# V transposes three products later, first heads loaded one stage ahead, and additions one batch ahead in the embedding loop

**Profiler page.** The page is one execution under the profiler, slowest core; times in us unless marked ns, Lnnn a source line. Parts: engine busy times, 40 slices in busy tenths (PEclk is TensorE's granted clock), DMA queues, the critical chain, the costliest instruction groups (busy, mean ns, idle before and its releaser), DMA issues. The chain is left out here.

```text
span 5167.0 us, 76662 instructions
## 1 busy us (share of the span) xinstructions
PE 4170.7 (81%) x17358; PEld 1615.7 (31%) x17359; DVE 4323.4 (84%) x8540; ACT 3419.9 (66%) x3515; POOL 2031.3 (39%) x2005
## 2 busy tenths in 40 slices
PE   3376787788778888888888888888888626999999
PEld 1122111111112222222222222222222225776678
DVE  6852999999989999999999999999999885435555
ACT  2155444444479999999999999999999832111111
POOL 5000222222245555555555555555555330620045
PEclk9975555555555555555555555555555555999999
DMA  3012000000023333333333333333333315212233
GB/s 57 6 26 49 7 7 7 7 7 7 6 49 81 80 77 81 80 77 81 80 78 80 80 79 79 80 79 78 80 81 77 77 34 160 90 60 77 77 101 97
DMA packets 914558, 324.99 MB, mean 63 GB/s; under 512 B 829109, under 2 KB 900959, under 8 KB 914207
## 3 DMA queue, kind: packets, MB, share of 16 engines
q1 hardware_dynamic: 893000, 283.40, 23.1%
q0 software_dynamic: 21504, 40.93, 3.0%
HBM read 61.52 MB, written 61.36 MB: 24 GB/s over the span
## 5 line engine op out<-in xcount | busy, mean ns | idle before, releaser
L1031 PE MATMUL scp<-st 16*128 16x512 f16 x1536 | 790.2, 615 | 301.9 <-ACT a L1075 168.1
L959 POOL TENSOR_SCALAR pw<-halv 128x1024 int16<-128x1024 f16 x768 | 804.1, 1047 | 537.4 <-DVE halv L1146 326.7
L1121 DVE SCALAR_TENSOR_TENSOR ex<-rem,sc,pw 128x1024 f32<-128x1024 f32 x768 | 978.6, 1274 | 42.5 <-ACT rem L1066 38.6
L1017 PE MATMUL rem<-lev,ident 128*128 128x512 f16 x1536 | 951.3, 619 | 54.8 <-POOL halv L968 31.2
L1018 PE MATMUL rem<-halv,mident 128*128 128x512 f16 x1536 | 973.2, 634 | 0.0
L1084 ACT ACTIVATE ex<-ex,esum 128x1024 f32<-128x1024 f32 x768 | 837.9, 1144 | 0.0
L1066 ACT ACTIVATE rem<-rem,sc 128x1024 f32<-128x1024 f32 x768 | 820.0, 1077 | 20.4 <-PE rem L1018 13.3
L1097 ACT ACTIVATE rat<-ex 128x2048 uint16<-128x2048 f32 x384 | 733.8, 1911 | 19.5
L713 ACT ACTIVATE dab<-sdf 128x1024 f32<-128x1024 f32 x384 | 393.5, 1025 | 510.9 <-PE sdf L691 510.9
L968 POOL TENSOR_SCALAR halv<-lev,sc 128x1024 f16<-128x1024 f16 x384 | 459.1, 1195 | 678.6 <-PE rem L1018 446.7
L1111 DVE TENSOR_SCALAR a<-scp,sc,nbst 128x1024 int16<-128x1024 f32 x480 | 640.9, 1335 | 97.4 <-PE scp L1031 95.9
(11 more groups left out here) (277 smaller groups left out, 5554.8 us busy)
## 6 DMA issues: line engine op xcount, KB each, us to landing
xs_scr<-zero SPq DMA_DIRECT2D x17, 768.0 KB, 6.7
xr<-xs_scr SPq DMA_DIRECT2D x136, 96.0 KB, 1.9
ys_scr<-yo SPq DMA_DIRECT2D x136, 96.0 KB, 1.6
qk_scr<-qk SPq DMA_DIRECT2D x128, 48.0 KB, 1.7
st<-qk_scr SPq DMA_DIRECT2D x96, 64.0 KB, 2.0
st<-qk_scr POOLq DMA_DIRECT2D x96, 64.0 KB, 2.6
trb<-rmu SPq DMA_TRANSPOSE x384, 3.7
x_scr<-xT SPq DMA_DIRECT2D x16, 384.0 KB, 3.5
```

Source lines behind the costliest of these rows:

```text
L959: g.tensor_scalar(pw2[m][:, t, :], halv[m][:, t, :], -128.0, 128.0 * (127 + 1024), ALU.mult, ALU.add).then_inc(s_p, 1)
L1017: pe.matmul(rem[t][:, cs], ident16[:, :], lev[m % 2][:, t, cs], start=True, stop=False)
L1031: ins = pe.matmul(scp[:, c * 512:(c + 1) * 512], stage[u][:, 0, q * P:(q + 1) * P], stage[u][:, 1, c * 512:(c + 1) * 512], start=True, sto ...
L1121: v.scalar_tensor_tensor(out=ex[m][:, t, :], in0=rem[t][:, :], scalar=s(KAPPA), in1=pw2[m][:, t, :].bitcast(BF16), op0=ALU.add, op1=ALU.mu ...
```

**Old kernel.**

- time, median of 3: 5168.87 us
- the profiled execution's own time: 5168.69 us
- its span in the profile: 5167.0 us
- busy share of TensorE, VectorE, ScalarE, GpSimd: 81%, 84%, 66%, 39%
- embedding loop, from VectorE's first addition to its last normalised tile: 22.45 to 137.05 us
- the two reductions of `xnT` on VectorE: 138.86 to 173.33 us
- projection block, first product to last V copy: 323.03 to 488.55 us
- first product of pass 1: 504.53 us
- last instruction of pass 1 on ScalarE: 1415.28 us
- last statistic ahead of pass 2 on VectorE: 1433.94 us
- ScalarE's table load at the start of pass 2: 1434.44 us, 1.28 us long

**Reference program.**

```python
def fq_act(x, bits=8):
    xmin, xmax = x.min(), x.max()
    scale = jnp.maximum((xmax - xmin) / (2.0 ** bits - 1.0), 1e-08)
    zp = jnp.round(-xmin / scale)
    q = jnp.clip(jnp.round(x / scale) + zp, 0.0, 2.0 ** bits - 1.0)
    return ((q - zp) * scale, scale)

h = segm_table[segment_label] + pos[None, :, :] + token_table[input_tensor]
x = _layernorm(h, axis=-1)
gmax = jnp.abs(x).max(axis=(0, 1))                  # per channel, over all tokens
cs = 2.0 ** round_ln(gmax ** ALPHA / wmax ** (1.0 - ALPHA))
xq, _ = fq_act(x / cs[None, None, :])
wq = fq_weight(qkv_w * cs[None, :])
hq, _ = fq_act(jnp.einsum('bnc,mc->bnm', xq, wq) + qkv_b)
q, k, v = hq.reshape(B, N, 3, H, hd).transpose(2, 0, 3, 1, 4)
attn, a_scale = fq_act(jnp.einsum('bhnd,bhmd->bhnm', q, k) * attn_scale)
attn = log_int_softmax(attn, a_scale)
out = jnp.einsum('bhnm,bhmd->bhnd', attn, v)
# then proj, residual, layernorm, and a mixture of experts with a shared expert
```

**Modification.**

- Embedding: VectorE adds up batch b + 1 between the normalisation of batch b and a new step that reduces batch b of `xnT` to its largest and (negated) smallest values in `xext`. `xn` has eight buffers in place of two. The block after it reduces `xext`. Inside the additions a wait is for the operation that is needed, and two others stand between where possible.
- Projection: the transposes of V product n are issued after product n + 3, their copies to `vall` after rounding n + 5.
- The buffers of the first two heads of pass 1 are allocated before the projection block. SyncE loads them once batch 0 is stored, and GpSimd makes their key sums and differences; the waits for the last stores move into pass 1.
- The first two heads of pass 2 are loaded in the block of statistics before it, and ScalarE's table is loaded there too.

```diff
+    def until(self, n, seen=None):
+        self.eng.wait_ge(self.sem, self.base * self.per + n if self.per else self.base + n)
+        if seen is not None:
+            self.eng.sem_inc(seen, 1)
...
-            xn = sb0("xn", [P, 2, C], F32)
+            xn = sb0("xn", [P, TPB, C], F32)
...
-                    PER = 2 * HB + 2 * TPB + 2
                     first = ch.n
-                    with v.Fori(0, B) as b:
-                        ch = Chain(v, s_ch, b * PER + first)
-                        for u in range(HB):
+                    ADD, PER = 2 * HB + 2 * TPB + 1, 2 * HB + 2 * TPB + 4
+
+                    def summed(b, ch, seen):
+                        done = {}
+
+                        def e(u):
+                            v.wait_ge(s_seg, b * HB + u + 1)
+                            if u >= 2:
+                                ch.until(done["h", u - 2], seen)
+                            ch.go(v.tensor_tensor(e1[:, u % 2, :, :], gps[u][:, :, :], posb[:, 2 * u:2 * u + 2, :], ALU.add))
+                            done["e", u] = ch.n
+
+                        def h(u):
                             p = 2 * (u % (EB // 2))
-                            step = b * HB + u
-                            v.wait_ge(s_seg, step + 1)
                             v.wait_ge(s_gath[u % (EB // 2)], b * 32 + 32)
-                            ch.link(v.tensor_tensor(e1[:, u % 2, :, :], gps[u][:, :, :], posb[:, 2 * u:2 * u + 2, :], ALU.add))
-                            ins = v.tensor_tensor(h0[:, ds(b * TPB + 2 * u, 2), :], e1[:, u % 2, :, :],
-                                                  tokb[:, p:p + 2, :], ALU.add)
-                            ch.link(ins)
+                            ch.until(done["e", u], seen)
+                            ch.go(v.tensor_tensor(h0[:, ds(b * TPB + 2 * u, 2), :], e1[:, u % 2, :, :], tokb[:, p:p + 2, :],
+                                                  ALU.add))
+                            done["h", u] = ch.n
+
+                        def stats(u):
+                            ch.until(done["h", u], seen)
                             v.sem_inc(s_used, 1)
                             for t in (2 * u, 2 * u + 1):
                                 ch.go(v.bn_stats(bst[:, t, :], h0[:, ds(b * TPB + t, 1), :].rearrange("p a c -> p (a c)")))
-                        ch.join()
-                        v.sem_inc(s_seen, 1)
+                        e(0)
+                        e(1)
+                        for u in range(HB):
+                            h(u)
+                            if u + 2 < HB:
+                                e(u + 2)
+                            if u:
+                                stats(u - 1)
+                        stats(HB - 1)
+                        ch.join(seen)
                         for u in range(TPB):
                             ch.go(v.bn_aggr(mv[:, u, :], bst[:, u, :]))
-                        ch.join()
-                        ch.link(v.tensor_scalar(mv[:, :, 1], mv[:, :, 1], EPS, None, ALU.add))
+                        ch.join(seen)
+                        ch.link(v.tensor_scalar(mv[:, :, 1], mv[:, :, 1], EPS, None, ALU.add), seen)
                         v.sem_inc(s_var, 1)
+
+                    def normalised(b, ch, seen):
                         v.wait_ge(s_std, b + 1)
-                        ch.link(v.reciprocal(rstd[:, :], std[:, :]))
+                        ch.link(v.reciprocal(rstd[:, :], std[:, :]), seen)
                         for u in range(TPB):
-                            p = u % 2
 
                             v.wait_ge(s_tr, b * TPB + u + 1)
-                            v.tensor_scalar(xn[:, p:p + 1, :], h0[:, ds(b * TPB + u, 1), :], mv[:, u, 0:1],
+                            v.tensor_scalar(xn[:, u:u + 1, :], h0[:, ds(b * TPB + u, 1), :], mv[:, u, 0:1],
                                             rstd[:, u:u + 1], ALU.subtract, ALU.mult).then_inc(s_xn, 1)
+
+                    def extremes(b, ch):
+                        v.wait_ge(s_ev, b * TPB + TPB + 2)
+                        v.sem_inc(s_seen, 1)
+                        rows = xnT[:, :, ds(b * N, N)]
+                        ch.go(v.tensor_reduce(xext[:, 0, :, ds(b, 1)].rearrange("p c a -> p (c a)"), rows, axis=AX.X,
+                                              op=ALU.max))
+                        ch.go(v.tensor_reduce(xext[:, 1, :, ds(b, 1)].rearrange("p c a -> p (c a)"), rows, axis=AX.X,
+                                              op=ALU.min, negate=True))
+                    summed(0, ch, None)
+                    assert ch.n == first + ADD, (ch.n, first + ADD)
+                    with v.Fori(0, B - 1) as b:
+                        ch = Chain(v, s_ch, b * PER + first + ADD)
+                        normalised(b, ch, s_seen)
+                        summed(b + 1, ch, s_seen)
+                        extremes(b, ch)
                     assert ch.n == PER, (ch.n, PER)
+                    ch = Chain(v, s_ch, (B - 1) * PER + first + ADD)
+                    normalised(B - 1, ch, None)
+                    extremes(B - 1, ch)
+                    ch.join()
 
                 @block.tensor
                 def _(pe):
                     pe.wait_ge(s_const, 3)
-                    pe.sem_inc(s_tr, 2)
+                    pe.sem_inc(s_tr, TPB)
...
-                    ch.link(v.tensor_reduce(cst[:, :, 0], xnT[:, :, :], axis=AX.X, op=ALU.max))
-                    ch.link(v.tensor_reduce(cst[:, :, 1], xnT[:, :, :], axis=AX.X, op=ALU.min, negate=True))
+                    ch.link(v.tensor_reduce(cst[:, :, 0], xext[:, 0, :, :], axis=AX.X, op=ALU.max))
+                    ch.link(v.tensor_reduce(cst[:, :, 1], xext[:, 1, :, :], axis=AX.X, op=ALU.max))
...
+                    def turned(b, n):
+                        b, m = (b, n - TURN) if n >= TURN else (b - 1, n - TURN + U)
+                        c2, j = divmod(m, MJ)
+                        if j >= 6:
+                            pe.wait_ge(s_v, b * 4 + c2 * 2 + j - 6 + 1)
+                            pe.wait_ge(s_vfree, b * 4 + c2 * 2 + j - 6 + 1)
+                            for q in range(4):
+                                ins = pe.transpose(vps[j - 6][:, q, :], vb[:, j - 6, q * P:(q + 1) * P], ident16[:, :])
+                            ins.then_inc(s_vt, 1)
+
+                    def product(b, n):
+                        c2, j = divmod(n, MJ)
+
+                        pe.wait_ge(s_int, b * U + n + 1)
+                        for c in range(2):
+                            ins = pe.matmul(hps[n % 4][:, :], wq16[:, c, j * P:(j + 1) * P],
+                                            xqT[:, c, ds(b * N + c2 * 512, 512)], start=(c == 0), stop=(c == 1))
+                        ins.then_inc(s_mm, 1)
+
+                    for n in range(U):
+                        product(0, n)
+                        if n >= TURN:
+                            turned(0, n)
+                    with pe.Fori(1, B) as b:
                         for n in range(U):
-                            c2, j = divmod(n, MJ)
-
-                            pe.wait_ge(s_int, b * U + n + 1)
-                            for c in range(2):
-                                ins = pe.matmul(hps[n % 4][:, :], wq16[:, c, j * P:(j + 1) * P],
-                                                xqT[:, c, ds(b * N + c2 * 512, 512)], start=(c == 0), stop=(c == 1))
-                            ins.then_inc(s_mm, 1)
-                            if j >= 6:
-
-                                pe.wait_ge(s_v, b * 4 + c2 * 2 + j - 6 + 1)
-                                pe.wait_ge(s_vfree, b * 4 + c2 * 2 + j - 6 + 1)
-                                for q in range(4):
-                                    ins = pe.transpose(vps[j - 6][:, q, :], vb[:, j - 6, q * P:(q + 1) * P], ident16[:, :])
-                                ins.then_inc(s_vt, 1)
+                            product(b, n)
+                            turned(b, n)
+                    for n in range(TURN):
+                        turned(B, n)
...
+                    def place(b, n):
+                        b, m = (b, n - PLACE) if n >= PLACE else (b - 1, n - PLACE + U)
+                        c2, j = divmod(m, MJ)
+                        if j >= 6:
+                            k = j - 6
+                            act.wait_ge(s_vt, b * 4 + c2 * 2 + k + 3)
+                            heads = 8 if k == 0 else 4
+                            src = vps[k][:, :, 0:heads * HD].rearrange("p q (h d) -> p h q d", h=heads)
+                            act.activation(vall[:, ds(b * H + 8 * k, heads), c2 * 4:c2 * 4 + 4, :], src,
+                                           ACT.Copy).then_inc(s_vfree, 1)
+
+                    def integers(b, n):
+                        j = n % MJ
+                        act.wait_ge(s_mm, b * U + n + 1)
+                        act.wait_ge(s_ifree, b * U + n + 1)
```

(147 more changed lines are left out.)

20 lines of the change are left out of this document (2 added, 18 removed).

**After the run.** Run time went down by 1.8%.

The changed kernel takes 5074.91 us (median of 4 runs, 5073.89 to 5077.78); beside it the kernel before took 5168.0 us. The ratio is 0.9821 with a 95% interval of 0.9804 to 0.9838, a gain of 93 us.

A forecast was written before the change was run, and what follows sets the result against it. Every stage waits for the one before, TensorE pacing the projection and VectorE the embedding. Savings 37 + 20 + 14 + 2.5 = 73.5, less about 1 for longer code, take 5168.9 to 5096 us; range 5084 to 5112 us.

The forecast's parts named there:

- Projection: Projection stage, 165.5 us: without TensorE's waits for `vb` it shrinks to about 128 us, minus 37; granted clock falls towards 0.50.
- Embedding: Embedding stage, paced by VectorE: waits between dependent operations (12.9 + 6.3 + 4.9 us) go, reductions are only cut up; minus 20.
- Start of pass 1: Before pass 1, TensorE idle 16.5 us: first heads loaded and paired during the projection leave only the stage change; minus 14.
- Start of pass 2: Before pass 2, first product 3.5 us after the last statistic: load and ScalarE's table now lie earlier; minus 2.5.
- The slower end that the prediction named: Projection and embedding: `qk` stores lag, reductions hold back gathers, both stages keep their length; about 5185 us; slower: 0.02.

**Why the prediction was right about the direction and wrong about the size.**

The kernel gained 93 us where 72.5 were forecast. The main cause of the gain is the new order of transposes and copies in the projection block, which took away most of TensorE's pauses and with them raised its granted clock from 0.61 to 0.88. That block alone went from 165.5 to 103.75 us, 61.8 us where 37 were forecast, and the rise of the clock is what the forecast lacked. With only the new order in the kernel before, it took 5107.8 us, 61 us less; with only that order put back into the changed kernel it took 5136.2 us, 61 us more.

- **Projection, the step that failed.** The prediction said that the block would shrink to TensorE's own work of about 121 us, a gain of 37 us, and that the granted clock of 0.61 "will fall towards 0.50 without those pauses". The clock rose to 0.88. TensorE's own work was then not 121.4 but 82.2 us busy for the same matmuls, and ScalarE, busy for 99.1 us, set the length. ScalarE's busy time was no fixed size either: it had been 112.9 us for the same instructions, when they were paced by TensorE's products. I had read the full-clock moments as what the pauses gave back, while in this block the pauses went with the loss of the clock. The waits themselves were larger than the 40.9 us that the forecast went by, 43.6 us over the whole block, and fell to 11.2 us. The run that shows this most plainly added 96 useless matmuls to the old kernel, inside the pauses: the clock rose from 0.61 to 0.80 and the block got 15.8 us shorter, though TensorE still waited for the same data. Whether the length of the pauses or the share of busy time counts is not shown, as that run changed both. The Trainium skill, in "TensorE: Matmul & The Clock Gate", under "What's actually happening", says that half rate is the default and activity releases it. The traces of this block agree: 0.61 with the pauses, 0.88 without. Pass 1 doesn't fit so simply, at 0.50 with TensorE busy for 726 of 911 us. The same page, under "A second HAM failure mode: psum-queue depth-cycling", tells of a kernel in which short idle gaps between groups of matmuls make the clock swing between its two levels; the old block's mean of 0.61 and the fourteen matmuls that took 3.41 us and then 5.79 us in the run with filled pauses are of that kind.
- **Distance of the transposes.** With each V transpose one product behind its own in place of three the block took 127.2 us at 0.80. The waits for the clipped V were 33.5 us in all, single ones over 2 us, against 11.2 us with three products. Probably a faster TensorE runs ahead of ScalarE within its ring of four buffers; that was not tried by itself.
- **Embedding, right in mechanism, 20 forecast and 18.5 measured.** The forecast was that the waits between dependent operations would go and that the two long reductions would only be cut into pieces. Three groups of VectorE's waits, 24.1 us, fell to 3.4 us, and a batch with its reductions took 15.3 us in place of 18.6, which is 23 us over seven of the eight batches. A wait of 4.3 us for the load of the weights appeared, which the two long reductions had covered; the prediction had not asked what else ran under them.
- **Start of pass 1, right.** With the first heads loaded and paired during the projection only the change of block was to be left: 14 forecast, 13.5 measured. What is left is 2.4 us.
- **Start of pass 2, missed.** The earlier loads and the earlier table load were to give 2.5 us, and nothing came (22.2 us and 22.3 us from the end of pass 1). The four loads were moved ahead of GpSimd's reduction over the partitions, and a configuration instruction stands behind them. The reduction ran 5.6 us after that instruction. It was 5.6 us before the change as well, but the configuration stood 0.5 us behind the end of pass 1 (1415.8 and 1415.28 us), and now 3.6 us (1325.2 and 1321.57 us). VectorE's wait for the result therefore grew from 4.5 to 7.6 us and took back what the early loads gave. With the loads placed behind the reduction the stretch took 19.35 us. The Trainium skill's "GPSIMD Engine Reference", under "2.1 Instruction dispatch", gives about 6 us for the first call to a freshly loaded kernel. The traces are near it, with 5.6 us from the configuration to the reduction, though in the changed kernel VectorE's statistics, which the reduction waits for, had been ready since 1323.6 us.
- **The slower end that the prediction named** was that the stores can't follow a faster projection and that the reductions in the embedding loop hold back the gathers, at 5185 us. It did not come. SyncE's stores followed a block that was over a third shorter: VectorE's clips of the queries and keys have 2.7 us of waits that aren't for ScalarE, all on its own operations, and none for a store. In the embedding VectorE waited 0.6 us for gathered token rows.

Open: the rest of the kernel, untouched, was 1.6 us shorter in the profiled execution, less than the 4 us by which runs of the changed kernel differ. And in pass 1 the clock is 0.50 throughout in every run, though TensorE is busy for 726 of 911 us there and its regular pauses, 0.5 to 0.8 us, are about as long as those of the changed projection block; no run here says why. The length of the pauses is therefore not all that the clock depends on.

**What to carry to other kernels.**

Where a mean clock between the two levels (here 0.61) goes with regular waits of TensorE, price the removal of the waits twice: once for the waits and once for the same work at the full clock. Then ask which engine is next, since it sets the gain (here ScalarE at 99 of 104 us), and don't take that engine's old busy time (112.9 us) as its floor. Filling the waits with matmuls that nothing reads is a small test of whether the clock will follow; here it took 15.8 us off the block. Choose the distance of dependent work on TensorE by the pace that it will have at full clock: one product was too little here (127 us), three were enough (104 us). Before moving work ahead of a rarely used GpSimd operation look for a configuration instruction in front of it, and keep that first.

**What the runs showed of the hardware that was not expected.**

- TensorE's granted clock over the projection block was 0.61 and 0.65 with about 1.4 us of pause at each V tile, 0.80 with those pauses partly filled or with the transposes one product later, and 0.88 and 0.90 where the longest regular pause was 0.6 us. With 96 matmuls more the block was shorter (149.7 us against 165.5 us).
- Without the long pauses the clock still fell to the half level now and then. With the new order alone in the kernel before, a run of ten matmuls usually took about 2.5 us. Once, with no pause over 0.64 us ahead of it, four transposes took 0.61 us and then fourteen matmuls 5.55 us (timeline of TensorE):

```profile
392.21 0.61 PE L556 MATMUL vps<-ident,vb 128*128 128x128 f16 x4 [0.55 <-DVE vb L629]
...
393.90 5.55 PE L564 MATMUL ips<-xqT,wq 96*128 x14
```

- VectorE's clip from int16 to f16 takes 0.35 us, and 0.85 us while GpSimd makes the key pairs. The timeline of the changed kernel at the end of the projection block:

```profile
401.55 0.35 DVE L685 TENSOR_SCALAR qk<-hi,sc 128x512 f16<-128x512 int16 x1 [0.32 <-ACT hi L660]
...
401.78 4.61 POOL L584 TENSOR_TENSOR kpair<-st 16x512 f16<-16x512 f16 x4 [99.68 <-DMA st<-qk_scr]
...
402.22 0.85 DVE L685 TENSOR_SCALAR qk<-hi,sc 128x512 f16<-128x512 int16 x1 [0.32 <-ACT hi L660]
```

  GpSimd's four additions end at 406.4 us, and the clip that starts at 406.85 us takes 0.35 us again. With the new order alone, and so without GpSimd's work in it, the block took 102.1 us in place of 103.75.
- GpSimd's reduction over the partitions runs 5.6 us after its configuration instruction, whether the four loads stand ahead of it or not (1325.2 to 1330.8 us, and 1324.3 to 1329.85 us).
